# The NF4 stage of a two-layer transformer kernel: signs from ScalarE, products in 64x64 tiles, sums scaled by VectorE

### What does this kernel compute?

```python
def nf4_quant_dequant(w):                  # blocks of 64 along a row
    flat = w.reshape(-1, 64)
    absmax = max(abs(flat), axis=1)
    normalized = flat / where(absmax == 0, 1.0, absmax)
    bounds = (NF4_CODE[:-1] + NF4_CODE[1:]) * 0.5      # 15 bounds, 16 codes
    idx = searchsorted(bounds, normalized)
    return (NF4_CODE[idx] * absmax).reshape(w.shape)
x = x + attn(layernorm(x))
gate = einsum('bsd,hd->bsh', layernorm(x), dq1)        # w1, w2: 1376 x 512
up   = einsum('bsd,hd->bsh', layernorm(x), dq2)
x = x + einsum('bsh,dh->bsd', silu(gate) * up, dq3)    # w3: 512 x 1376
```

### Which lines change?

Seven of the fifteen thresholds (of units 1 to 10) are evaluated by ScalarE as Sign, with a scale and an offset that put the bound between two floats; a sign is -1 or 1, so its step is halved and the constant SIGN_SUM is added when the sum is scaled. The table of steps is made anew: eight steps of VectorE masks and two of the signs have one part, five of the signs have two, 20 parts in all, where each step had one before. Products are in 64x64 tiles: the two halves of the partitions hold w1 and w2 (a), and each tile (a, j) has a 64x64 diagonal. The sums stand in banks 0 to 3, one set. VectorE scales them straight out of PSUM with block maxima that small DMAs have placed, takes the low halves of weights and h, and normalises; GpSimd keeps only the powers of the norms. The transposes are of float32 values. Output sums 0 and 1 are added to in the loop, 2 in its last round. Three quarters of the residual sum move into the attention.

```diff
-WS0 = 122.02900695800781
+WS0 = 78.63308715820312
...
+SIGNS = [0, 1, 3, 5, 7, 10, 12]
+ZERO = NF4.index(0.0)
...
+                if k in SIGNS:
+                    first, factors = 2.0, np.array([1.0])
+                else:
+                    first, factors = 1.0, a
+                parts = (step / first / factors).astype(np.float16).astype(np.float64)
+                near = np.nonzero(np.abs(factors * first * parts - step) <= 2.0 ** -23 * abs(target))[0]
+                ways = [(reached + factors[m] * first * parts[m], twos,
+                         (first, [float(parts[m])]) if k in SIGNS else (float(parts[m]), [float(factors[m])])) for m in near]
+                two = f16_parts(step / first)
+                ways.append((reached + first * sum(two), twos + 1, (first, list(two))))
...
+SIGN_LINES = [sign_line(NF4_BOUNDS[k]) for k in SIGNS]
+SIGN_SUM = sum(sum(NF4_STEPS[k][1]) for k in SIGNS)
+MASKS = [k for k in range(len(NF4_BOUNDS)) if k not in SIGNS]
+STEPS = [k for pair in zip(MASKS, SIGNS) for k in pair][:9] + [MASKS[5], SIGNS[4], MASKS[6], SIGNS[5], MASKS[7], SIGNS[6]]
...
+            def place(self, sp, i):
+                sp.wait_ge(self.s_c, self.LEN * i + 1)
+                wait(sp, self.s_dq12, i - 1)
+                wait(sp, self.s_q, self.LEN_Q * (i - 1))
+                for a in range(2):
+                    for j in range(2):
+                        sp.dma_start(self.am12o[i % 2][64 * j:64 * j + 64, a, :], self.am[64 * a:64 * a + 64, j, :]).then_inc(self.s_am, 16)
...
+            def normalise(self, e, i, w3_in):
                 vn = self.vn[i % 2]
...
+                e.wait_ge(self.s_c, self.LEN * (i + 1))
+                if i >= 2:
+                    masks, signs = self.masks(i - 2)
+                    e.wait_ge(self.s_over, masks)
+                    wait(e, self.s_sign, signs)
+                e.tensor_tensor(self.blocks(vn[:, 0:2 * D]), self.blocks(self.raw[i % len(self.raw)][:, :]),
...
+            def compare(self, dve, unit, i, n, over):
+                k = (MASKS if i else STEPS)[n]
+                made = unit.masks(i - 1)[0] + n if i else n
+                place = made - len(STEPS) if i else made
+                if n == 0:
                     dve.wait_ge(unit.s_vn, 2 * (i + 1))
...
+                if place >= len(over):
+                    dve.wait_ge(unit.s_used, made - len(over) + 1)
+                first = NF4_STEPS[k][0] if k not in SIGNS or k >= ZERO else -NF4_STEPS[k][0]
+                dve.tensor_scalar(over[place % len(over)], unit.vn[i % 2][:, :], NF4_BOUNDS[k], first,
+                                  ALU.is_le if k < ZERO else ALU.is_gt, ALU.mult).then_inc(unit.s_over, 1)
+            def sign(self, act, unit, i, n, signs):
+                made = unit.masks(i - 1)[1] + n
+                if n == 0:
+                    act.wait_ge(unit.s_vn, 2 * (i + 1))
+                if made >= len(signs):
+                    act.wait_ge(unit.s_used_sign, made - len(signs) + 1)
+                act.activation(signs[made % len(signs)], unit.vn[i % 2][:, :], ACT.Sign, scale=SIGN_LINES[n][0],
+                               bias=self.offset[:, n:n + 1]).then_inc(unit.s_sign, 1)
+            def accumulate(self, pe, unit, i, at, over, signs):
+                k, last = STEPS[at], len(STEPS) - 1
+                if i and k in SIGNS:
+                    made = unit.masks(i - 1)[1] + SIGNS.index(k)
+                    mask = signs[made % len(signs)]
+                    pe.wait_ge(unit.s_sign, made + 1)
+                    used = unit.s_used_sign
+                else:
+                    made = unit.masks(i - 1)[0] + MASKS.index(k) if i else at
+                    mask = over[(made - len(STEPS) if i else made) % len(over)]
+                    pe.wait_ge(unit.s_over, made + 1)
+                    used = unit.s_used
+                first = sum(len(values) for _, values in NF4_STEPS[:k])
+                count = len(NF4_STEPS[k][1])
+                for part in range(count):
+                    ends = dict(start=(at == 0 and part == 0), stop=(at == last and part == count - 1))
+                    for a, j in ((0, 0), (1, 1), (0, 1), (1, 0)):
+                        half = slice(64 * a, 64 * a + 64)
+                        prod = pe.matmul(bank[a][64 * j:64 * j + 64, :], self.diag[half, first + part, :], mask[half, j * D:(j + 1) * D], **ends)
+                    if ends["stop"]:
+                        prod.then_inc(unit.s_acc12, 1)
+                    for a, j in ((0, 0), (1, 1), (0, 1), (1, 0)):
+                        half = slice(64 * a, 64 * a + 64)
+                        prod = pe.matmul(bank[2 + a][64 * j:64 * j + 64, 0:D // 2], self.diag[half, first + part, :],
+                                         mask[half, 2 * D + j * D // 2:2 * D + (j + 1) * D // 2], **ends)
+                prod.then_inc(used, 1)
...
+            NBUF, NSIGN = 5, 4
...
+                USES = 5
+                turn = lambda i, j: bank[6 + (USES * i + j) % 2]
+                DOWN_T, W12_T, GATE, UP = [lambda i: turn(i, 0), lambda i, a: turn(i, 1 + a), lambda i: turn(i, 3), lambda i: turn(i, 4)]
+                NORM_T = lambda m: bank[6 + m % 2]
...
+                DOWN = [bank[n] for n in (4, 5, 0, 1)]
+                NEXT = lambda m: bank[2 + m % 2]
...
+                        def scaled12(i):
+                            dve.wait_ge(s_acc12, i + 1)
+                            dve.wait_ge(w12_in.s_am, 64 * (i + 1))
+                            wait(dve, s_tp12, 2 * i)
+                            am = am12o[i % 2][:, :, :].rearrange("p a b -> p (a b)").unsqueeze(2).to_broadcast([P, 2 * D // BS, BS])
+                            dve.scalar_tensor_tensor(out=dq12[:, :, :].rearrange("p a (b c) -> p (a b) c", c=BS),
+                                                     in0=score[0][:, :, :].rearrange("p a (b c) -> p (a b) c", c=BS),
+                                                     scalar=SIGN_SUM if i else 0.0, in1=am, op0=ALU.add, op1=ALU.mult).then_inc(s_dq12, 1)
+                        def scaled3(i):
+                            if i == 0:
+                                dve.wait_ge(w12_in.s_used, w12_in.masks(0)[0])
+                                dve.wait_ge(w3_in.s_o, 128)
+                            else:
+                                dve.wait_ge(w12_in.s_used_sign, w12_in.masks(i)[1])
+                            wait(dve, s_tp3, i)
+                            am = am3o[:, i, :, :, :].rearrange("p i r g -> p i (r g)").unsqueeze(3).to_broadcast([P, 2, 2 * P // G32, G32])
+                            dve.scalar_tensor_tensor(out=dq3[:, :, :, :].rearrange("p i r (g c) -> p i (r g) c", c=G32),
+                                                     in0=score[1][:, :, 0:D // 2].rearrange("p i (b c) -> p i b c", c=G32),
+                                                     scalar=SIGN_SUM if i else 0.0, in1=am, op0=ALU.add, op1=ALU.mult).then_inc(s_dq3, 1)
+                        def weights_low(i, a):
+                            dve.wait_ge(s_whi, 2 * i + a + 1)
+                            w = w12p[i % 2][a]
+                            flat = lambda part: w[:, part, :, :].rearrange("p k n -> p (k n)")
+                            dve.tensor_tensor(flat(1), W12_T(i, a)[:, :], flat(0), ALU.subtract).then_inc(s_wlo, 1)
...
+                            mask(0)
+                            if i == 1:
+                                norm1.apply(dve, 0)
+                                norm1.apply(dve, 1)
+                            if old:
+                                scaled12(i - 1)
+                            mask(1)
+                            if i == 1:
+                                norm1.apply(dve, 2)
+                                norm1.apply(dve, 3)
+                            if old:
+                                scaled3(i - 1)
+                            mask(2)
+                            if i == 1:
+                                some(5)
+                                norm1.low(dve, 0, NORM_T(0))
+                                norm1.low(dve, 1, NORM_T(1))
+                            some(2)
+                            mask(3)
+                            some(1)
+                            if i == 1:
+                                norm1.low(dve, 2, NORM_T(2))
+                                norm1.low(dve, 3, NORM_T(3))
+                            if older:
+                                product(i - 2)
+                            some(1)
+                            mask(4)
+                            some(2)
+                            mask(5)
+                            some(1)
+                            if old:
+                                down_low(i - 1)
+                            mask(6)
+                            some(1)
+                            if old:
+                                weights_low(i - 1, 0)
+                            some(1)
+                            if older:
```

(112 more changed lines are left out.)

289 lines of the change are left out of this document (95 added, 194 removed).

### What does the profiler show before the change?

One profiled execution on the slowest core, in us unless ns is written; L12 is line 12 of the kernel. 1 busy time (PEld: TensorE's weight loads), 2 busy tenths in 40 slices (PEclk: granted clock), 3 DMA queues, 4 the chain that ended last, 5 costly groups with the idle time before them and its releaser, 6 DMA issues. The chain is left out here.

```text
span 625.2 us, 9111 instructions; the slowest of 8 cores (617.9 to 625.2 us)
## 1 busy us (share of the span) xinstructions
PE 481.9 (77%) x3427; PEld 229.1 (37%) x3427; DVE 460.8 (74%) x734; ACT 267.9 (43%) x648; POOL 204.0 (33%) x202
## 2 busy tenths in 40 slices
PE   2595768879369778878977889997653776859997
PEld 1252323323223333333433335453422444424544
DVE  6237887875699999999999993164358798546566
ACT  3223445444607535734553576322346555611110
POOL 3601224263623244234324432100527963400000
PEclk9998578779579999899899989999865777869999
DMA  8632000000100010011010001010635433000000
GB/s 251 223 67 79 11 2 2 3 2 1 67 27 8 34 35 21 14 34 35 0 36 0 1 0 52 1 50 2 226 120 171 174 117 102 4 2 0 1 18 17
DMA packets 19691, 31.38 MB, mean 50 GB/s; under 512 B 3392, under 2 KB 9152, under 8 KB 19392
## 3 DMA queue, kind: packets, MB, share of 16 engines
q1 hardware_dynamic: 18640, 30.11, 15.1%
q10 hardware_dynamic: 1008, 0.69, 0.5%
HBM read 26.63 MB, written 0.52 MB: 43 GB/s over the span
## 5 line engine op out<-in xcount | busy, mean ns | idle before, releaser
L1076 DVE TENSOR_SCALAR nf_over<-nf_vn 128x1536 f16<-128x1536 f32 x150 | 166.5, 1142 | 0.0
L1086 PE MATMUL score<-nf_over,nf_diag 128*128 128x512 f16 x450 | 117.6, 399 | 29.5 <-DVE nf_over L1076 26.2
L622 ACT ACTIVATE a_PT<-score 128x1024 f32<-128x1024 f32 (+2 forms) x80 | 64.6, 810 | 80.6 <-PE score L811 54.5
L645 DVE TENSOR_REDUCE a_Mx<-score 128x2 f32<-128x256 f32 (+2 forms) x96 | 79.8, 860 | 23.0 <-PE score L783 22.5
L1086 PEld LDWEIGHTS score<-nf_over,nf_diag 128*128 128x128 f16 x450 | 41.0, 102 | 92.6 <-DVE nf_over L1076 46.1
L811 PE MATMUL score<-a_Qst,a_Kst 50*128 50x128 f16 (+5 forms) x256 | 34.4, 313 | 44.8 <-DVE a_Mx L645 21.1
L1164 POOL TENSOR_TENSOR nf_dq_lo<-nf_dq,nf_dq_hi 128x1024 f16<-128x1024 f32 x11 | 26.2, 2380 | 93.8 <-ACT nf_dq_hi L1357 93.8
L535 POOL TENSOR_SCALAR_AFFINE_SELECT a_PT<-a_PT 128x256 f32<-128x256 f32 x64 | 27.9, 453 | 64.0 <-ACT a_PT L622 63.6
L797 PE MATMUL score<-a_Kst,a_Qst 48*128 48x128 f16 (+2 forms) x192 | 34.8, 368 | 12.9 <-DMA a_Qst<-a_qs 8.3
L827 PE MATMUL turn<-a_PT,a_V 128*32 128x128 f32 (+5 forms) x512 | 42.5, 446 | 1.3 <-DVE a_msp L655 1.1
L1352 ACT ACTIVATE nf_dq<-score,nf_am 128x64 f32<-128x64 f32 x176 | 37.3, 363 | 4.1 <-PE score L1086 2.2
(11 more groups left out here) (218 smaller groups left out, 1010.0 us busy)
## 6 DMA issues: line engine op xcount, KB each, us to landing
nf_raw<-in_w SPq DMA_DIRECT2D x11, 512.0 KB, 3.6
dq_unit<-in_w SPq DMA_DIRECT2D x5, 1024.0 KB, 7.8
nf_w<-in_w SPq DMA_DIRECT2D x1, 2816.0 KB, 16.9
w_raw<-in_wqkv SPq DMA_DIRECT2D x4, 512.0 KB, 9.1
xres<-in_w SPq DMA_DIRECT2D x2, 1024.0 KB, 6.0
ao<-in_w SPq DMA_DIRECT2D x2, 1024.0 KB, 7.0
nf_vn<-in_wqkv SPq DMA_DIRECT2D x4, 384.0 KB, 3.0
a_Qst<-a_qs SPq DMA_DIRECT2D x21, 64.0 KB, 2.6
```

The source lines that it names most:

```text
L622: act.activation(PT[hh][:, :, chunk_at[c]:chunk_at[c] + chunk_n[c]], score[pair_of["T", s, hh, c]][:, :, 0:chunk_n[c]], ACT.Exp, scale=sca ...
L645: dve.tensor_reduce(Mx[:, u, :, e, qt], score[pair_of["S", g, hh, t]][:, :, s_at[qt]:s_at[qt] + KEYS * (qt + 1)], AX.X, ALU.max).then_inc( ...
L1076: dve.tensor_scalar(over[n % len(over)], unit.vn[i % 2][:, :], NF4_BOUNDS[k], NF4_STEPS[k][0], ALU.is_le if k < NF4.index(0.0) else ALU.is ...
L1086: prod = pe.matmul(self.bank(i, c)[:, :], self.diag[:, at + part, :], over[n % len(over)][:, c * 512:(c + 1) * 512], start=(k == 0 and par ...
```

### How long did it take before?

| | |
|---|---|
| median of 3 runs | 628.39 us (627.32 to 637.95) |
| profiled execution | 627.01 us, span of its slowest core 625.2 us |
| PE, DVE, ACT, POOL busy | 481.9, 460.8, 267.9, 204.0 us |
| masks of the loop's units, L1076 | x150, 166.5 us |
| their products, L1086 | x450, 117.6 us, 29.5 idle before, 26.2 of it for nf_over |
| low halves of w1 and w2, L1164, POOL | x11, 26.2 us |
| normalising, L1043, POOL | x11, 27.0 us |
| busy at 380 to 400 us | PE 20.00, DVE 3.18, ACT 13.03, POOL 3.28 us |

### What did the forecast say?

The prediction took VectorE to set the loop's pace: 18.3 us a unit saves 32 us, output sums about 10, earlier residual sums 2, attention gives back 2; 42 us less than 628.4 makes 587 us, range 573 to 607.

### Faster or slower?

Run time went down by 5.6%.

The changed kernel takes 595.02 us (median of four runs), and the ratio of its time to that of the kernel before is 0.944, with a 95% interval of 0.935 to 0.953. Three of the four runs took 594.57 to 595.42 us; the fourth took 628.85, was in the slow state, with four cores at a granted clock of about 0.75, and is left out of the ratio. The profiled execution has a span of 592.9 us on its slowest core, core 1; core 5 needs 584.6.

The account below looks back on a forecast made before the run.

Parts of the forecast that it names:

- term for the loop: In the loop: 18.3 us a unit in place of 21.5, so ten units save 32 us.
- VectorE's work: In a loop unit: eight masks 7.1 us, added work 6.3, product and down 1.5, maximum and small ones 2.7; sum 17.6.
- the engines would wait for one another: In the loop: a unit's first product waits for both scalings of the last, as accumulators are single; 18.3 us a unit taken.
- TensorE: 15 to 17 us a unit forecast: In the loop: table products 6 to 8 us a unit if four tiles run together; 15 to 17 with the rest.
- The way to slower that was feared: In the loop: tiles two at a time, weight loads exposed, TensorE some 23 us a unit, 636 us; slower by over 2% 0.04.
- Behind the loop 10 us were forecast: Behind the loop: two output sums inside it and one in its last round take about 10 us from the TensorE-busy stretch.
- In front of the loop nothing net was forecast: Before the loop: residual sums made earlier give 2 us; the attention that carries unit 0 gives back about 2.

### Why the prediction held, and which of its terms did not

The forecast was 587 us, with 573 to 607 as its range, 42 us gained. The kernel took 595.02, with a ratio of 0.944 to the time before (0.935 to 0.953), some 35 us. Its term for the loop came out; those for the stretches in front of the loop and behind it were mis-sized, and it is luck that 6.9 us that nobody had forecast stand against the 10 that didn't come. Most of what lies between 587 and 595 us is one pair of cores: in each execution at about 595 us two neighbouring cores had a granted clock of 0.85 to 0.86 and ended some 8 us behind the slowest of the other six (592.9 and 584.6 us in the profile).

The main cause of the gain is that VectorE, which made fifteen masks a unit and was never idle, gave seven of them to ScalarE as signs. With the seven thresholds alone put back on VectorE the kernel took 637.1 us, and the loop from its first to its last mask 225.1 us on core 1, against 177.5 with the signs and 209.0 before the change. So the signs are worth 47.6 us, and everything else that was rebuilt costs the loop 16.1. What it added to VectorE is known from the trace (the scaling out of PSUM, 1,215 and 680 ns, the low halves and the normalising), and so is what it took away: before, masks had a mean of 1,154 ns beside GpSimd's passes, now 948. The two weren't measured apart from each other.

- The pace of the loop: 18.3 us a unit was forecast and 17.5 measured, a gain of 32 us forecast and 31.5 measured on core 1. That the gains agree so well is luck too. The forecast took 3.2 us (21.5 - 18.3) for each of ten units. Measured, a unit in the middle of the loop fell by 4.0 us, from 21.5 to 17.5, but there are fewer than ten of these: the eight steps between the block maxima of successive units went from 169.5 to 139.3 us, the first of them only from 18.1 to 16.9, and what is left of the loop at its ends gave 1.3 us. VectorE's work was put at 17.6 us, and the durations measured add up to nearly that: eight masks 7.6, the two scalings 1.9, the low halves of the weights 1.3 and of h 0.7, the normalising 1.9, the product of gate and up and the low half of w3 together 1.5, the maximum and the small ones 2.6, together 17.5. But durations may not be added so: an instruction starts before the record of the last one ends (a scaling of 1.22 us at 256.09 is followed by a mask at 257.22, and that mask of 0.95 by the next instruction 0.87 later), and VectorE is busy 134.19 of 150 us, so 15.9 of 17.75 us a unit (177.5 / 10). The wait for others makes up the difference.
- That the engines would wait for one another was right, and the wait has a name: VectorE stands 1.9 us a unit before the product of gate and up (15.5 us in eight waits), because TensorE can start the sums of the unit only after the scaling, and makes `up` behind them. With the small instructions of VectorE set into that wait and nothing else changed, the loop fell from 177.5 to 171.2 us.
- TensorE: 15 to 17 us a unit forecast, 136.25 of 150 measured, or 16.1. The four 64x64 tiles run together at no loss: 768 columns of four tiles take 0.32 us. The Trainium skill's page "TensorEngine Tiling (Array Packing)", section "64×64 Mode (4 tiles)", lists four tiles, one for each pairing of a half of the SBUF partitions with a half of the PSUM partitions; these are the four that the kernel uses, and the 0.32 us are what they take here. The way to slower that was feared, tiles two at a time and 636 us, didn't come. TensorE isn't the limit: with 40 of its 160 table products of a unit left out the loop was 174.2 us, 3.3 less, where 16 would have come had TensorE set the pace.
- Behind the loop 10 us were forecast and nothing came: from the last mask to the next layer's projection it is 57.2 us before and 57.4 after. This is the step that failed. The output products do end sooner (34.0 us behind the last mask, 46.8 before). But the next layer waits for VectorE's four residual sums with their norms, some 4.5 us each. Before, sum 3 was made last and these ran beside its products; now all four sums end within 2 us of each other, and the first residual sum starts 32.5 us behind the last mask, later than the 28.8 before. With sum 3 made last again the projection came 53.3 us behind the last mask, 4.1 earlier. With all four sums made behind the loop, in the new order, the last output product came 45.0 us behind the last mask and the projection 68.4: the sums kept in the loop do give 11 us, and what was changed behind the loop took them back. The order of sum 3 is shown to be 4.1 of these; the other 7 stay open. The forecast had read TensorE busy and VectorE idle at 380 to 400 us as a stretch limited by products to its end.
- In front of the loop nothing net was forecast, and the first mask comes 6.9 us earlier. Four residual sums of GpSimd, 1.26 us each from 156.5 us on, have become one of 0.69 us on VectorE at 156.4, as three quarters were moved into the attention; a part of the 6.9 us is only the order, as the masks no longer wait for the norm to be applied.
- Behind the projection nothing was forecast, and time came back: 2.5 us on core 5 and 13.2 on core 1, the slowest. In the profile core 1 takes 71.8 us for the last feed-forward part at a mean granted clock of 0.86, where core 5 takes 65.1 at 0.96 and core 1 took 63.8 at 0.98 before the change. The levels are 1.2 and 2.4 GHz, so 0.86 is a mean over both. In this part the lower clock was seen on cores 0 and 1 of this profile alone: in the profiles of the six experiments, whose kernels don't differ in this part, all cores take 63.7 to 65.3 us for it. But pairs of neighbouring cores with a clock of 0.84 to 0.86 over the whole execution are in three of those six profiles too, where they came to the first mask some 5 us later than the others, and in executions of the kernel before (635.4 and 632.7 us at 0.86, beside 617.3 to 625.3 on the other six cores). So the 8 us aren't shown to follow from the change, and what brings the pair about is open. Times of single experiments may be compared with 595 us only with this in mind; the lengths of stretches on core 1 are the better measure.

### What carries over to other kernels?

When one engine is never idle, count what a change adds to it as well as what it removes: here seven masks moved were worth 47.6 us to the loop, and the rest of the rebuilding cost 16.1 of them. Where an engine waits for a known handover, the cheapest gain may be an order: two lines that put small instructions into a 1.9 us wait gave 6.3 us. And when products behind a loop get shorter, look at what consumes them: here the output products ended 12.8 us earlier and the next layer began no earlier, and 4.1 us came back when one sum was again left to the end, so that the consumer of the first sums could run beside its products. And look at the span of every core before the slowest one is explained: here the slowest was 8 us behind for a lower clock.

### What did the runs show of the hardware?

- Four 64x64 tiles of float16, issued in the order (0,0), (1,1), (0,1), (1,0), reach the full rate: eight products with eight weight loads in 0.32 us, 768 columns at 2.4 GHz, where the granted clock is 1.00.
- GpSimd disturbs VectorE by whole passes. The kernel before, in order of time:

```profile
309.90 2.49 POOL L1043 TENSOR_TENSOR nf_vn<-nf_raw,nf_ra 128x1024 f32<-128x1024 f32 x1 [2.01 <-DVE nf_ra L1019]
...
310.55 1.86 DVE L1022 TENSOR_TENSOR nf_sq<-nf_am 128x16 f32<-128x16 f32 x1
```

The squares of 16 columns last until the pass ends (312.41 and 312.39), and take 0.16 us in the changed kernel, where GpSimd is quiet. The Trainium skill's page "SBUF — State Buffer", section "Summary: rules for kernel authors", has such a pair block: of an instruction of VectorE with two SBUF inputs and one of GpSimd that reads SBUF, the second waits until the first is over. The trace agrees. With the normalising alone put back on GpSimd, and the next unit's maxima made earlier, the masks' median was 950 ns and the longest 1,479, where before the longest was 2,867; the loop was 5.7 us shorter than with the normalising on VectorE in that order (165.5 and 171.2 us). So work on GpSimd can pay beside VectorE when few of its passes meet VectorE's instructions.
- ScalarE's Sign of 1,536 columns of float32 takes 1,571 ns, beside 948 for a VectorE mask of the same size.
- Two neighbouring cores can have a lower granted clock than the other six for a stretch of an execution, and the stretch isn't always the same: in the last feed-forward part here (71.8 us at 0.86 on core 1, 65.1 at 0.96 on core 5), in front of the loop in the run with the normalising on GpSimd (0.66 on core 6 at 60 to 120 us, 0.77 on core 0; the first mask at 163.3 and 157.7 us).
